# Pair sums for all chunks made right behind the marks, and ranks and list positions of a row group one block later

**Profiler page.** The page is one execution under the profiler, slowest core; times in us unless marked ns, Lnnn a source line. Parts: engine busy times, 40 slices in busy tenths (PEclk is TensorE's granted clock), DMA queues, the critical chain, the costliest instruction groups (busy, mean ns, idle before and its releaser), DMA issues.

```text
span 3021.4 us, 68918 instructions
## 1 busy us (share of the span) xinstructions
PE 2683.3 (89%) x21976; PEld 2167.9 (72%) x21977; DVE 1692.2 (56%) x3617; ACT 932.5 (31%) x1818; POOL 271.6 (9%) x218
## 2 busy tenths in 40 slices
PE   3873999999999999998599999995599999999998
PEld 2761777777777777776498888885477777777776
DVE  9996788787877878774423323334133333333333
ACT  1333444444444444446411111111122222222221
POOL 0000000000000000000002012203111211211212
PEclk9995999999999999999799999997799999999999
DMA  3000221121211212121266566656221221221121
GB/s 116 0 1 7 74 74 72 70 76 70 76 70 71 75 70 76 70 76 41 56 175 186 161 204 185 184 159 246 71 32 32 32 32 31 33 32 31 33 32 25
DMA packets 163865, 238.37 MB, mean 79 GB/s; under 512 B 19867, under 2 KB 159420, under 8 KB 163056
## 3 DMA queue, kind: packets, MB, share of 16 engines
q1 hardware_dynamic: 136026, 203.50, 21.2%
q0 software_dynamic: 20736, 27.32, 5.1%
q10 hardware_dynamic: 7020, 6.40, 0.6%
HBM read 124.74 MB, written 113.06 MB: 79 GB/s over the span
## 4 chain that ended last, share of the span: by engine, by line
PE 68%; DVE 15%; issue 12%; DVEq 2%; ACT 1%; DMA 1%; POOL 1%; ACTq 0%; POOLq 0%; SPq 0%
PE ps L971 26%; PE ps L1123 16%; PE ps L1140 9%; PE ps L942 3%; PE ps L954 3%; PE ps L1132 2%; DVE late L1473 2%; PE ps L932 2%; DVE late L1385 2%; DVE hid L1379 2%; DVE late L1396 2%; DVE late L1414 2%; DVE w L1309 1%; PE ps L926 1%; PE ps L884 1%
## 5 line engine op out<-in xcount | busy, mean ns | idle before, releaser
L971 PE MATMUL ps<-w 128*128 128x256 f16 x9604 | 1147.6, 277 | 32.4 <-DVE tick L1637 32.0
L971 PEld LDWEIGHTS ps<-w 128*128 128x128 f16 x9604 | 937.0, 100 | 154.4 <-issue 32.9
L1123 PE MATMUL ps<-w,tiles 128*128 x1696 | 507.0, 451 | 2.9 <-DVE hid L1810 2.3
L1473 DVE TENSOR_TENSOR late<-late,w 128x1792 bf16<-128x1792 bf16 (+1 forms) x392 | 381.3, 985 | 129.7 <-PE ps L954 122.5
L1123 PEld LDWEIGHTS ps<-w,tiles 128*128 128x128 f32 x1696 | 321.7, 190 | 155.9 <-issue 4.9
L746 ACT CAST w<-ps 128x896 f16<-128x896 f32 x343 | 310.7, 906 | 153.7 <-PE ps L954 143.7
L714 ACT ACTIVATE tiles<-ps 128x392 bf16<-128x392 f32 x294 | 186.0, 632 | 453.1 <-PE ps L932 452.9
L1140 PE MATMUL ps<-late,hid 114*128 x1272 | 298.1, 384 | 3.5 <-DVE tiles L1838 3.5
L632 POOL DMA_INDIRECT expert_lists<-late,pos_i x98 | 98.5, 1005 | 2015.0 <-DVE pos_i L1754 1987.3
L1810 DVE TENSOR_TENSOR hid<-hid,ps 128x684 f32<-128x684 f32 x106 | 91.9, 867 | 329.6 <-PE ps L1132 294.3
L1140 PEld LDWEIGHTS ps<-late,hid 114*128 114x128 f32 x1272 | 234.1, 191 | 34.3 <-issue 4.1
(11 more groups left out here) (230 smaller groups left out, 2616.2 us busy)
## 6 DMA issues: line engine op xcount, KB each, us to landing
cells<-w SPq DMA_DIRECT2D x343, 224.0 KB, 1.9
w<-cells SPq DMA_DIRECT2D x343, 224.0 KB, 3.1
tiles<-expert_lists SPq DMA_DIRECT2D x106, 130.0 KB, 2.0
w<-in_w SPq DMA_DIRECT2D x3, 2736.0 KB
acc<-in_x SPq DMA_DIRECT2D x1, 6144.0 KB
late<-in_x SPq DMA_DIRECT2D x48, 128.0 KB, 2.0
out_rows<-acc ACTq DMA_DIRECT2D x48, 128.0 KB
late<-in_w SPq DMA_DIRECT2D x24, 114.0 KB
```

The source lines that it names most:

```text
L971: mm = nc.tensor.matmul(psSum[dr], cells[q][:, c], parts[:, part, q * CELLS + c], start=q == 0 and c == 0 and part == 0, stop=q == BATCHES ...
L1123: mm = nc.tensor.matmul(ps[:, 2 * a + c, 0:HH], xT[:, r, k], w13[:, a, k, bass.ds(e * HP + c * HH, HH)], start=k == 0, stop=k == KC - 1)
L1473: ins = v.tensor_tensor(cell_hot[u % 2][a][:, 0:cells_of // 2], at.unsqueeze(2).to_broadcast([P, cells_of // 2, P, 2]), pair_numbers.unsqu ...
```

**Old kernel.**

- time, median of 3 runs: 3021.55 us (3019.38 to 3022.79)
- profiled execution, its own time: 3023.53 us
- its span: 3021.4 us
- TensorE products busy: 2683.3 us, 89%
- VectorE busy: 1692.2 us, 56%
- ScalarE busy: 932.5 us, 31%
- GpSimd busy: 271.6 us, 9%
- mean granted TensorE clock: 0.955

**Reference program.**

```python
def _L0_gnn_ref(x, edge_index, W1, b1, W2, b2):
    src, dst, norm = _gcn_norm(edge_index, n)      # rsqrt(degree) of both ends; self loops added
    def conv(z, W, b):
        h = z @ W
        msg = h[src] * norm[:, None]
        return jax.ops.segment_sum(msg, dst, num_segments=n) + b
    z = jax.nn.relu(conv(x, W1, b1))
    z = conv(z, W2, b2)
    nrm = jnp.maximum(jnp.linalg.norm(z, axis=-1, keepdims=True), 1e-12)
    return z / nrm
...
def _L0_ffn_ref(x, router_w, w1, w2, w3):
    ...
    probs = jax.nn.softmax(flat @ router_w.T, axis=-1)
    topk_probs, topk_idx = jax.lax.top_k(probs, 2)
    topk_probs = topk_probs / (jnp.sum(topk_probs, axis=-1, keepdims=True) + 1e-09)
    ...
    h = jax.nn.silu(h1) * h3
    y = jnp.einsum('neh,ech->nec', h, w2)
    out = jnp.einsum('ne,nec->nc', gates, y)
...
x = x + _L0_gnn_ref(_layernorm(x, axis=-1), edge_index, L0_gnn_W1, L0_gnn_b1, L0_gnn_W2, L0_gnn_b2)
x = x + _L0_ffn_ref(_layernorm(x, axis=-1)[None], L0_ffn_router_w, L0_ffn_w1, L0_ffn_w2, L0_ffn_w3)[0]
```

**Modification.** Three edits. `prefix` treats chunk 0 like the others: three products with sums of pairs and one with the marks in place of six with the marks, so it waits for `pairs` too. `pairs` sums all 18 pairs of columns instead of 15, and stands directly behind `marks` of the same block in the turn before, instead of behind the first two slot one-hots of the turn that uses it. In the second loop the list positions are cut off from `choose` as `place`, which VectorE runs at the end of the next block's work; TensorE's `ranks` come behind the fourth batch (and the transpose) of the block after the one at whose end they stood.

```diff
--- before.py
+++ after.py
@@ -914,20 +914,13 @@
                     nc.tensor.matmul(psPrefix[:, 0:CHUNK].rearrange("p (g t) s -> p g t s", t=2), less_upper[:],
                                      marks_buf[:, g:g + CHUNK // 2, 0:NB].rearrange("p g s t -> p g t s"), start=True, stop=True, skip_group_check=True)
                     if c == 0:
-                        for t in reversed(range(reach - 1)):
-                            nc.tensor.matmul(psPrefix[:, t + 1:reach], less_ones[:],
-                                             marks_buf[:, g + t // 2, 0:NB, t % 2].unsqueeze(1).to_broadcast([P, reach - 1 - t, NB]),
-                                             start=False, stop=True, skip_group_check=True)
-                    else:
-
-                        if c == 1:
-                            pe.wait_ge(pairs_made, b + 1)
-                        for q in reversed(range((reach - 1) // 2)):
-                            nc.tensor.matmul(psPrefix[:, 2 * q + 2:reach], less_ones[:],
-                                             pair_marks[:, g + q, 0:NB].unsqueeze(1).to_broadcast([P, reach - 2 - 2 * q, NB]),
-                                             start=False, stop=True, skip_group_check=True)
-                        nc.tensor.matmul(psPrefix[:, 0:CHUNK].rearrange("p (g t) s -> p g t s", t=2)[:, :, 1], less_ones[:],
-                                         marks_buf[:, g:g + CHUNK // 2, 0:NB, 0], start=False, stop=True, skip_group_check=True)
+                        pe.wait_ge(pairs_made, b + 1)
+                    for q in reversed(range((reach - 1) // 2)):
+                        nc.tensor.matmul(psPrefix[:, 2 * q + 2:reach], less_ones[:],
+                                         pair_marks[:, g + q, 0:NB].unsqueeze(1).to_broadcast([P, reach - 2 - 2 * q, NB]),
+                                         start=False, stop=True, skip_group_check=True)
+                    nc.tensor.matmul(psPrefix[:, 0:CHUNK].rearrange("p (g t) s -> p g t s", t=2)[:, :, 1], less_ones[:],
+                                     marks_buf[:, g:g + CHUNK // 2, 0:NB, 0], start=False, stop=True, skip_group_check=True)
                     carried = cap_row[:, 0:NB] if c == 0 else near[0:1, c - 1, CHUNK // 2, 0:NB, 0]
                     nc.tensor.matmul(psPrefix[:, 0:reach], ones_b[0:1, :], carried.unsqueeze(1).to_broadcast([1, reach, NB]),
                                      start=False, stop=True, skip_group_check=True).then_inc(prefix_made, 1)
@@ -1095,13 +1088,15 @@
                     aggregate(q, BATCHES * d + q, d, d % 2)
                     if d >= 3 and q == 3:
                         turn_t(d - 3)
+                    if q == 3 and d - 2 in POSTS:
+                        ranks(POSTS[d - 2])
                 if d >= 3:
                     route(d - 3)
-                if d - 1 in POSTS and d > 1:
-                    ranks(POSTS[d - 1])
             for b in range(NB - 3, NB):
                 turn_t(b)
                 route(b)
+                if b + 1 in POSTS:
+                    ranks(POSTS[b + 1])
             ranks(len(SIZES) - 1)
 
 
@@ -1363,7 +1358,7 @@
                     def pairs(b):
 
                         gate(dve, marks_made, b + 1)
-                        v.tensor_tensor(pair_marks[:, CHUNK // 2:], marks_buf[:, CHUNK // 2:, :, 0], marks_buf[:, CHUNK // 2:, :, 1], ALU.add).then_inc(pairs_made, 1)
+                        v.tensor_tensor(pair_marks, marks_buf[:, :, :, 0], marks_buf[:, :, :, 1], ALU.add).then_inc(pairs_made, 1)
 
                     def ends(b, window):
 
@@ -1505,8 +1500,6 @@
                     if slots_of_next:
                         slot_hots(d + 1, 0)
                         slot_hots(d + 1, 1)
-                    if bucket:
-                        pairs(d + 2)
                     cell_hots(d, dr, 2, 0)
                     cell_hots(d, dr, 2, 1)
                     if slots_of_next:
@@ -1533,6 +1526,7 @@
                     if bucket:
                         window_sum(d + 2)
                         marks(d + 3)
+                        pairs(d + 3)
                         rank(d + 2, window)
                         keep_ranks(d + 2, window)
 
@@ -1550,6 +1544,7 @@
                     halve(1)
                     window_sum(1)
                     marks(2)
+                    pairs(2)
                     (window1,) = load_windows(1, 1)
                     rank(1, window1)
                     keep_ranks(1, window1)
@@ -1745,6 +1740,12 @@
                 for k in range(2):
                     v.tensor_tensor(rows_of[:, :, GATES.start + k], gates[k], rd, ALU.mult)
 
+            def place(g):
+
+                n, at = SIZES[g], FIRSTS[g]
+                some = slice(at, at + n)
+                pr, wk = prob[:, some], work[:, some]
+                masks = [mask[k][:, some] for k in range(2)]
                 dve.wait_ge(ranks_made, g + 1)
                 then(v.tensor_tensor(wk, by_expert(base_row, n), psRank[:, 0:n], ALU.subtract))
                 v.tensor_tensor(base_row, base_row, psRank[:, n], ALU.subtract)
@@ -1769,8 +1770,11 @@
                     need(made(v.reciprocal(column(red, b - 1), column(red, b - 1))))
                     residual(b - 1)
                     moments_of(b - 1)
+                if b - 1 in POSTS:
+                    place(POSTS[b - 1])
                 if b in POSTS:
                     choose(POSTS[b])
+            place(len(SIZES) - 1)
             dve.wait_ge(scatter_ready, len(SIZES))
             then(v.tensor_tensor(count, base_row, first_row, ALU.subtract))
             v.tensor_scalar(ering_i[:, 0, :], base_row, part[:, 0:1], None, ALU.add).then_inc(fill_ready, 1)
```

**Predicted.** The prediction took the handover between VectorE and TensorE to set the first loop's pace, though TensorE is busy nearly all the time. First loop +56, prologue +1, second loop -33, tail +3 gave +27 us: 3048 us, range 3032 to 3063.

**After the run.** New time over old: 1.030, so slower.

The changed kernel takes 3111.82 us in the median of 4 runs (3110.47 to 3113.04), against 3021.2 us (3019.38 to 3022.79): a ratio of 1.030, 95% interval 1.0282 to 1.0318. It is slower by 90.6 us, more than three times the predicted loss and outside the range.

What follows compares the result with a forecast made beforehand.

Steps and rivals of the forecast that it cites:

- the price of the move of the pair sums in the first loop: First loop: pair sums directly behind the marks lengthen VectorE's stretch by 1.2 us in each of 47 blocks, +56 us.
- the handover between the two engines: First loop: VectorE waits 2.37 us for TensorE's build, TensorE 0.68 us for slot one-hots; this sets the pace.
- The cheaper chunk 0: First loop: chunk 0's cheaper products come ahead of TensorE's wait and only lengthen it, so they give nothing.
- The second loop: Second loop: mask stop and slower products cost 8.3 us a group; 1.6 us wait stays; five groups save 6.6 each, -33 us.
- The tail: Tail: the sixth group's ranks stand behind a route that waits for ScalarE, and VectorE waits for them, +3 us.
- The other side: First loop: pair sums at half price, 0.5 us a block, lose 24 us, time 3016 us; faster by over 0.2%: 0.10.

**Why the prediction was wrong.**

The prediction had the direction right and the size wrong: 3048 us (3032 to 3063) was forecast, 3111.8 us measured. The step that failed is the price of the move of the pair sums in the first loop, +56 us: it counted VectorE's longer stretch alone and put the effect on TensorE's clock at nothing. The lowered clock cost another 53 us.

**The main cause.** The pair sums were put between the marks and the ranks, on the stretch of VectorE operations that TensorE waits for in every block of the first loop. This costs twice. The stretch grew from 10.05 to 11.29 us, 1.24 us a block. And TensorE, which now waits 0.86, 1.17 and 0.67 us in a block where it waited 0.73 and 0.68 us, has its clock lowered from 2.4 to 1.2 GHz once in every block, against ten times in 46 blocks before. Over 47 blocks the loop lost 109 us. With products that nothing uses put into the first two of these waits, and the longer stretch left as it was, the clock fell 8 times in 46 blocks and the loop lost 56 us: 56 us are the stretch, the other 53 us the clock. That such products do nothing but hold the clock up is shown on the kernel before: put into its wait ahead of the build they took the ten falls away and gave only 16 us.

**The stretch of VectorE was priced right.** The prediction added 1.2 us a block, from the 0.93 us of the smaller operation scaled by its size and a wait on the marks, and multiplied by 47: +56 us, which is what was left of the loss with the waits filled. The prediction also said that the handover between the two engines sets the pace, though TensorE was busy 94% of the time (916 of 975 us in the middle of the loop). That held: where the clock stayed up a block grew from 21.6 or 22.0 us to 22.8 or 23.3 us, by the 1.24 us of the stretch.

**The clock was priced only where it had been seen to fall.** For the second loop the prediction read 8.81 us for 56 products where 6.13 us is usual, and counted that as a lowered clock. For the first loop it took the products' durations as fixed, although the granted clock there already stood at 0.98 and two waits of about 0.7 us stood close together. The step should have asked what 1.2 us more of waiting does to a clock that already falls in 10 blocks of 46. With it the clock fell in all 46, and behind a fall 12 slot products took 1.18 us in place of 0.77 us and the 14 products with the cells 2.64 us in place of 1.69 us. On the Trainium skill's page "TensorE: Matmul & The Clock Gate", the section "A second HAM failure mode: psum-queue depth-cycling" tells of a kernel in which brief idle moments between groups of matmuls make the clock swing between its two levels, and says that the throughput then pays for each fall and recovery. This trace agrees, with waits of TensorE of at most 1.2 us for another engine and 46 low stretches in 46 blocks. That the idleness is the cause is shown by the kernels with filled waits: 8 low stretches in 46 blocks with VectorE's longer stretch unchanged, and none in the kernel before.

**The cheaper chunk 0.** It was forecast to give nothing, since its products come ahead of TensorE's wait and only lengthen it. They gave nothing, but the longer wait was not free. With the pair sums moved and chunk 0 still formed from the marks the kernel took 3109.4 us, against 3138.1 us when chunk 0 was formed from pair sums as well: 29 us more. Some 7 us of that is the larger operand, 0.16 us in each of 47 blocks. The low stretches of the clock lasted 184 us in 46 blocks in place of 157 us, and 27 us more at half the clock are some 14 us by estimate. Whether the form of chunk 0 or the larger operand makes them longer was not tried.

**The second loop.** -33 us was forecast, -28.1 us measured. The sum was slightly off: 5.73 us of stop for the mask of a group and 2.68 us of slower products are 8.4 us a group, not 8.3, and less 1.6 us for the wait that stays five groups give 34 us. The transpose ahead of the ranks waits 1.77 us in place of the forecast 1.6 us, and the clock stays up, as forecast. What was missed is a wait of TensorE for cells read back, 4.8 us in five waits. SyncE's queue asks for the next x block before the next cells, and that request waits for VectorE's residual of the block, which the choice of experts delays. In the kernel before TensorE stood still for the mask meanwhile (5.73 us), and waited for no cells; once that stop was gone, the late cells showed. That this request holds up the cells is read from the order of the queue in the trace and was not tried. With the edit of the second loop alone the kernel took 3001.65 us against 3022.32 us.

**The tail.** +3 us was forecast for the sixth group's ranks, which now stand behind a route; from the last sums to the experts' first transpose it is 61.5 us against 58.2.

**The other side.** The way named for a faster kernel, the pair sums half hidden, did not come: nothing of them was hidden, and the stretch grew by 1.24 us for an operation of 1.09 us.

**What to carry to other kernels.**

Where two engines hand work back and forth, find the stretch of the slower side between two handovers, and price each operation put into it in full. In this kernel the place that cost nothing was behind the handover, where the pair sums had been. Then ask what the added wait does to TensorE's clock: here a granted clock of 0.98 in the loop stood for ten falls in 46 blocks, and 1.2 us of waiting more in a block of 22 us turned them into one in every block and nearly doubled the loss. Split a change of two parts before judging it: here one part cost 3.8% and the other gained 0.75%, and the gain could be had alone.

**What the runs showed of the hardware.**

With waits of TensorE of 0.86, 1.17 and 0.67 us in a block, and work between them, its clock fell in every block; with waits of 0.73 and 0.68 us it fell in 10 blocks of 46. No single long stop was needed. Useless products in the waits held it up: in the kernel before, 8 products of 128 columns (0.62 us) ahead of one wait of 0.73 us took ten low stretches to none and 3023.03 to 3007.1 us.

The pair sums, a VectorE addition that reads every second element of the marks, take twice as long per result as the compare that makes the marks: 900 results in 1.09 us against 1800 in 1.08 us. An addition of the same size whose operands lie side by side (L1386) takes 0.63 us. The Trainium skill's page "VectorE: DVE Perf Modes", section "Mode 2×_1P — pack two bf16 into one 32-bit read", says that two results per cycle need 16-bit elements that lie next to each other. The trace agrees, in these three rows of the kernel after.

```profile
516.66 0.63 DVE L1386 TENSOR_TENSOR late<-late 128x900 bf16<-128x900 bf16 x1
...
519.21 1.08 DVE L1356 TENSOR_TENSOR w<-late,w 128x1800 bf16<-128x1800 bf16 x1
520.44 1.09 DVE L1361 TENSOR_TENSOR w<-w 128x900 bf16<-128x900 bf16 x1
```
